# Column copies by VectorE and ScalarE for the eighth tile of odd groups in a GNN kernel

**Profile.** One profiled execution on the slowest core, in us unless ns is written; L12 is line 12 of the kernel. 1 busy time (PEld: TensorE's weight loads), 2 busy tenths in 40 slices (PEclk: granted clock), 3 DMA queues, 4 the chain that ended last, 5 costly groups with the idle time before them and its releaser, 6 DMA issues.

```text
span 6130.4 us, 52887 instructions
## 1 busy us (share of the span) xinstructions
PE 2826.7 (46%) x15486; PEld 2601.2 (42%) x15487; DVE 1491.3 (24%) x3168; ACT 428.4 (7%) x691; POOL 4496.8 (73%) x4806
## 2 busy tenths in 40 slices
PE   4333333333333434344444434458556555555565
PEld 3333333333333333333333333346555555555555
DVE  5111111111111111211211211224333333333333
ACT  3000000000000000000000000002111111111111
POOL 1677777777777677777777777757777777777776
PEclk9655655655555665665556566557877777778777
DMA  2211111111111111111111111114333333333332
GB/s 44 43 28 27 28 28 28 28 28 28 28 28 28 27 27 28 30 30 30 30 30 30 30 30 30 30 46 114 85 86 85 86 85 86 86 85 86 85 86 77
DMA packets 286385, 299.25 MB, mean 49 GB/s; under 512 B 134878, under 2 KB 185828, under 8 KB 286040
## 3 DMA queue, kind: packets, MB, share of 16 engines
q0 software_dynamic: 150048, 205.17, 15.6%
q1 hardware_dynamic: 135116, 93.13, 5.4%
q10 hardware_dynamic: 1168, 0.30, 0.0%
HBM read 274.19 MB, written 24.07 MB: 49 GB/s over the span
## 4 chain that ended last, share of the span: by engine, by line
POOL 67%; issue 23%; PE 4%; DMA 2%; DVE 2%; DVEq 1%; POOLq 1%; SPq 0%; ACT 0%; ACTq 0%
POOL gath L431 67%; PE ps_a L1094 3%; DMA gath<-conv_table,idx 2%; DVEq L292 1%; PE ps_z L1200 1%; DMA target_table<-hidden 0%; POOLq L437 0%; PE ps_z L1067 0%; DVE onehot L510 0%; PE ps_e L1189 0%; PE ps_z L1139 0%; DMA conv_table<-t_sb 0%; DVE onehot_t L570 0%; DVE idx L648 0%; POOLq L438 0%
## 5 line engine op out<-in xcount | busy, mean ns | idle before, releaser
L431 POOL DMA_INDIRECT gath<-conv_table,idx x3126 | 2950.9, 944 | 1000.4 <-issue 939.0
L1094 PE MATMUL ps_a<-onehot,gath 128*64 128x128 f32 x6252 | 1403.1, 418 | 2370.9 <-DMA gath<-conv_table,idx 2363.4
L1094 PEld LDWEIGHTS ps_a<-onehot,gath 128*64 128x64 f32 x6252 | 1269.1, 225 | 2492.6 <-issue 2207.5
L431 POOL DMA_INDIRECT gath<-source_table,idx x1563 | 1515.8, 970 | 509.4 <-issue 475.4
L1189 PE MATMUL ps_e<-b_win,onehot_t 128*128 128x128 f32 x3126 | 658.5, 396 | 813.5 <-DVE onehot_t L786 813.5
L1189 PEld LDWEIGHTS ps_e<-b_win,onehot_t 128*128 128x128 f32 x3126 | 610.3, 299 | 850.4 <-issue 457.3
L645 DVE TENSOR_TENSOR acc<-ps_a,acc 64x128 f32 (+1 forms) x588 | 166.1, 283 | 3165.0 <-PE ps_a L1094 3153.5
L637 DVE TENSOR_TENSOR onehot<-ps_a,rel_col 128x1024 f32<-128x1024 f32 x588 | 714.3, 1215 | 29.4 <-ACT acc L918 17.0
L798 DVE TENSOR_TENSOR hidden<-ps_e,gath 128x1024 f32<-128x1024 f32 x196 | 239.4, 1221 | 1259.3 <-DMA gath<-source_table,idx 1245.8
L1094 PE MATMUL ps_a<-onehot,hidden 128*128 128x128 f32 x3126 | 460.3, 310 | 1.8 <-ACT hidden L993 1.8
L1094 PEld LDWEIGHTS ps_a<-onehot,hidden 128*128 128x128 f32 x3126 | 454.4, 231 | 2.7 <-ACT hidden L993 2.7
(11 more groups left out here) (122 smaller groups left out, 871.2 us busy)
## 6 DMA issues: line engine op xcount, KB each, us to landing
rel_bc<-relative_targets_bf SPq DMA_DIRECT2D x196, 256.0 KB
gath<-conv_table,idx POOLq DMA_INDIRECT x3126, 2.4
gath<-source_table,idx POOLq DMA_INDIRECT x1563, 2.6
b_win<-target_table SPq DMA_DIRECT2D x196, 64.0 KB
source_table<-onehot_t SPq DMA_DIRECT2D x25, 256.0 KB, 2.4
target_table<-hidden SPq DMA_DIRECT2D x25, 256.0 KB, 2.5
conv_table<-t_sb SPq DMA_DIRECT2D x5, 640.0 KB, 7.9
conv_table<-t_sb SPq DMA_DIRECT2D x25, 128.0 KB, 2.0
```

Of the source, the lines that this page charges most:

```text
L431: pool.indirect_dma_start(out=gath[:, s, c, 0:width], out_offset=None, in_=table, in_offset=bass.IndirectOffsetOnAxis(ap=idx[:, s, c:c + 1 ...
L1094: last = pe.matmul(ps_a[0:lhs.shape[1], k, 0:W], lhs, onehot[:, k, c, :], start=(c == 0), stop=(c == n - 1))
```

**Old kernel.**

- time, median of 3 (lowest to highest): 6129.66 us (6129.59 to 6131.2)
- the profiled execution's own time: 6132.17 us
- its span: 6130.4 us
- busy: PE, PEld, DVE, ACT, POOL: 46%, 42%, 24%, 7%, 73%
- the chain that ended last, by engine: POOL 67%, issue 23%, PE 4%, DMA 2%, DVE 2%
- stretch 1000 to 2000 us (first convolution): busy PE, DVE, ACT, POOL: 381.17, 168.19, 7.56, 755.89 us
- stretch 2500 to 4000 us (second convolution): busy PE, DVE, ACT, POOL: 611.92, 290.43, 74.57, 1134.22 us
- stretch 4300 to 6000 us (edge pass): busy PE, DVE, ACT, POOL: 968.41, 568.82, 189.80, 1292.22 us

**Computes.**

```python
def gcn_conv(x, edge_index, W, b, num_nodes):
    # src, dst: the edges and one loop per node
    deg = jax.ops.segment_sum(jnp.ones_like(dst, dtype=x.dtype), dst, num_segments=num_nodes)
    dinv = jnp.where(deg > 0, jax.lax.rsqrt(deg), 0.0)
    norm = dinv[src] * dinv[dst]
    h = x @ W
    msg = h[src] * norm[:, None]
    return jax.ops.segment_sum(msg, dst, num_segments=num_nodes) + b

def _L0_gnn_ref(x, edge_index, W1, b1, W2, b2):
    h = jax.nn.relu(gcn_conv(x, edge_index, W1, b1, n))
    return jax.nn.relu(gcn_conv(h, edge_index, W2, b2, n))

def _L1_gnn_ref(x, edge_index, W1, b1, W2, b2):
    # edges and loops; D = 64, hidden 128
    edge_features = jnp.concatenate([x[src], x[dst]], axis=-1)
    h = jax.nn.relu(edge_features @ W1 + b1)
    edge_out = h @ W2 + b2
    agg = jax.ops.segment_sum(edge_out, dst, num_segments=n)
    return agg / jnp.clip(counts, 1.0)[:, None]

h = jnp.maximum(_layernorm(x, axis=-1), 0.0)
x = x + _L0_gnn_ref(h, edge_index, L0_gnn_W1, L0_gnn_b1, L0_gnn_W2, L0_gnn_b2)
h = jnp.maximum(_layernorm(x, axis=-1), 0.0)
x = x + _L1_gnn_ref(h, edge_index, L1_gnn_W1, L1_gnn_b1, L1_gnn_W2, L1_gnn_b2)
```

**Modification.** In the odd groups of the two convolution passes GpSimd gathers seven tiles instead of eight. The table of source rows is also kept transposed in SBUF (`u_cols`, in partitions 64 to 127 of `acc`, one column per node; ScalarE writes it when a pass starts). For the eighth tile SP loads the 128 source indices into one partition. VectorE and ScalarE each load 64 of them into registers and copy the 64 columns so addressed, one instruction of 64 x 1 elements each, into `cols`; half of the 64 in the step of one group, half in that of the next. TensorE transposes the 64 x 128 block into PSUM, and ScalarE copies it to `col_rows`, where the group's eighth matmul reads it. ScalarE's chunk work moves from a loop of its own into its loop over the groups, and some semaphores are merged. The diff, cut to its core:

```diff
@@ -26,6 +26,10 @@
 HG = DG // 2
 TABLE_PIECE = 5
 EARLY = 8
+COL_TILE = GT - 1
+COL_SLOTS = (1, 3, 5, 7)
...
         return LAST_TILES if isinstance(g, int) and g == G - 1 else GT
+
+    def has_columns(p, g, s):
+
+        return p in CONVS and s in COL_SLOTS and not (isinstance(g, int) and g >= G - 1)
+
+    def pool_tiles(p, g, s):
+
+        return COL_TILE if has_columns(p, g, s) else tiles(g)
+
+    def pool_count(p, g, s):
+
+        each = 16 * (COL_TILE if p in CONVS and s in COL_SLOTS else GT)
+        return uses(g, s, SLOTS) * each + 16 * pool_tiles(p, g, s)
+
+    def column_use(p, g, s):
+
+        return (CONVS.index(p) * COLS_EACH + uses(g, s, SLOTS) * len(COL_SLOTS) + COL_SLOTS.index(s))
+
+    def index_loads(p, g, s):
+
+        first, j = CONVS.index(p) * COLS_EACH, COL_SLOTS.index(s)
+        k = (first + j) % 2
+        return len([v for v in range(first + j) if v % 2 == k]) + uses(g, s, SLOTS) * (len(COL_SLOTS) // 2)
+
+    def column_buffer(p, s, n):
+
+        return (CONVS.index(p) * COLS_EACH + COL_SLOTS.index(s)) % n
 
     def uses(g, s, ring):
 
...
@@ -114,6 +147,10 @@
             (1024, (ROUNDS + 2) * SLOTS), (1280, G), (1536, 1), (1544, 1)))
         a_rows = onehot_t[:, :, :].rearrange("p k (c f) -> p k c f", f=H)[:, :, 0:CB, :]
         b_rows = hidden[:, :, 0:CB, :]
+        u_cols = acc[D:2 * D, :]
+        cols = hidden[D:2 * D, 0, 0:COL_BUFS, :]
+        col_idx = hidden[0:1, 1, 0:2, :].bitcast(I32)
+        col_rows = b_win[:, :, 0:D]
         sweep_rel = hidden[:, 1, :, :].rearrange("p c f -> p (c f)")
...
                                       "the table holds windows up to the group's greatest target")
+
+        def load_values(eng, row):
+            _, values = nc.values_load_multi_w_load_instructions(
+                row, engines=[eng.engine], min_val=0, max_val=N - 1,
+                skip_runtime_bounds_check_because="sources are nodes, at most N - 1")
+            return values
+
+        def copy_columns(eng, copy, p, g, s, first, n, copied, whole):
+
+            u, k, b = column_use(p, g, s), column_buffer(p, s, 2), column_buffer(p, s, COL_BUFS)
+            eng.wait_ge(col_idx_loaded[k], index_loads(p, g, s) * 16 + 16)
+            eng.wait_ge(cols_turned, u + 1)
+            eng.sem_inc(any_turn, 1)
+            for j, node in enumerate(load_values(eng, col_idx[0:1, k, first:first + n])):
+                last = copy(cols[:, b, first + j:first + j + 1], u_cols[:, bass.ds(node, 1)])
+            if whole:
+                last.then_inc(copied, 1)
+
+        def column_steps(eng, copy, p, start, n, copied):
+
+            half = n // 2
+            copy_columns(eng, copy, p, COL_SLOTS[0], COL_SLOTS[0], start, half, copied, False)
+            copy_columns(eng, copy, p, COL_SLOTS[0], COL_SLOTS[0], start + half, half, copied, True)
+
+            def step(g, s):
+                part = s % 2
+                ahead = 3 - part
+                g, s = g + ahead, (s + ahead) % SLOTS
+                if not isinstance(g, int) or g < G - 1:
+                    copy_columns(eng, copy, p, g, s, start + part * half, half, copied, part == 1)
+            return step
 
         def load_base(eng, g):
...
@@ -345,7 +412,19 @@
                 sp.wait_ge(rows_ready["conv2"], c + 1)
                 sp.dma_start(u_tab["conv2"][bass.ds(c * CN, CN), :].rearrange("(b p) d -> p b d", p=P),
                              t_sb[:, bass.ds(c * CB, CB), :]).then_inc(table_stored["conv2"], 16)
-            for_chunks(sp, store_table)
+            def load_columns(p):
+                def body(g, s):
+                    if not has_columns(p, g, s):
+                        return
+                    u, k = column_use(p, g, s), column_buffer(p, s, 2)
+                    sp.wait_ge(cols_by_dve, u + 1)
+                    sp.wait_ge(cols_by_act, u + 1)
+                    sp.dma_start(col_idx[0:1, k, :], src[bass.ds(g * GE + COL_TILE * P, P)].rearrange(
+                        "(a n) -> a n", a=1)).then_inc(col_idx_loaded[k], 16)
+                return body
+
+            for_groups(sp, load_columns("conv1"), {SLOTS - 1: lambda c, g: store_table(c, 0)})
+            late_chunks(sp, store_table)
 
             def store_chunk(table, rows, copied, stored):
...
@@ -361,9 +440,7 @@
             def store_sources(chunks, when):
                 for c in chunks:
                     store_source(c, c % 2, a_stored[when][c % 2])
-            with sp.If(is_ordered(sp) > 0):
-                with sp.Fori(0, AHEAD) as c:
-                    store_source(c, 0, a_stored_early)
+            for_groups(sp, load_columns("conv2"), {3: lambda c, g: store_source(c, 0, a_stored_early)}, BEHIND + 1)
             late_lists(sp, store_sources)
...
@@ -435,13 +512,13 @@
             def gather_pass(p, table, width):
                 def body(g, s):
                     pool.wait_ge(slot_ready[p], g + 1)
-                    pool.sem_inc(gather_turn, 1)
-                    gather_group(table, width, s, tiles(g), gathered[p][s])
+                    pool.sem_inc(any_turn, 1)
+                    gather_group(table, width, s, pool_tiles(p, g, s), gathered[p][s])
                 for_groups(pool, body)
 
                 def sweep_gather(g, n, j):
                     pool.wait_ge(sw[p]["staged"], n + 1)
-                    pool.sem_inc(gather_turn, 1)
+                    pool.sem_inc(any_turn, 1)
                     gather_group(table, width, 0, GT, sw[p]["gathered"])
                 sweep(pool, sweep_gather)
 
...
@@ -681,12 +758,14 @@
                 make_onehot(p, 0, 0)
                 dve.wait_ge(acc_started[p], 2 + CHUNKS)
                 dve.sem_inc(added[p], 2)
+                columns = column_steps(dve, dve.tensor_copy, p, 0, BY_DVE, cols_by_dve)
 
                 def body(g, s):
                     if not (isinstance(g, int) and g + 1 >= G):
                         make_onehot(p, g + 1, (s + 1) % 2)
                     add_window(p, g, s % 2, D)
                     stage_next(p, g, s)
+                    columns(g, s)
                 for_groups(dve, body, chunk)
                 sweep_sums(p, D)
 
...
@@ -915,16 +995,31 @@
 
                 def start_acc(c, k):
                     act.wait_ge(rows_turned[p], c + 1)
-                    act.activation(acc[0:D, bass.ds(c * CN, CN)], ps_e[0:D, k, 0:CN], ACT.Copy
+                    act.activation(acc[0:D, bass.ds(c * CN, CN)], ps_e[0:D, k, 0:CN], ACT.Copy)
+                    act.activation(u_cols[:, bass.ds(c * CN, CN)], ps_e[0:D, k, 0:CN], ACT.Copy
                                    ).then_inc(acc_started[p], 1)
                 for_chunks(act, start_acc)
 
+            def column_groups(p, chunk):
+                act.wait_ge(acc_started[p], CHUNKS + 2)
+                columns = column_steps(act, lambda out, col: act.activation(out, col, ACT.Copy), p,
+                                       BY_DVE, P - BY_DVE, cols_by_act)
+
+                def body(g, s):
+                    if has_columns(p, g + 1, (s + 1) % SLOTS):
+                        t = (s + 1) % SLOTS
+                        k = column_buffer(p, t, 2)
+                        act.wait_ge(cols_turned, column_use(p, g + 1, t) + COL_BUFS + 1)
+                        act.activation(col_rows[:, k, :], ps_e[:, k, 0:D], ACT.Copy).then_inc(col_rows_ready, 1)
+                    columns(g, s)
+                for_groups(act, body, chunk)
+
             start_from_own("conv1")
 
-            with act.If(is_ordered(act) > 0):
-                with act.Fori(0, AHEAD) as c:
-                    act.wait_ge(scaled["conv1"], c + 2)
-                    stage_chunk("conv1", c, D, c * SLOTS + BEHIND * SLOTS)
+            def stage_first(c, g):
+                act.wait_ge(scaled["conv1"], c + 2)
+                stage_chunk("conv1", c, D, g)
+            column_groups("conv1", {0: stage_first})
 
             start_from_own("conv2")
 
@@ -936,22 +1031,27 @@
             def copy_source(c, k, ps):
                 return act.activation(a_rows[:, k], ps.rearrange("p (b f) -> p b f", f=H), ACT.Copy)
 
-            with act.If(is_ordered(act) > 0):
-                with act.Fori(0, AHEAD) as c:
-                    stage_chunk("conv2", c, D, c * SLOTS + BEHIND * SLOTS)
-                    take_root(bass.ds(c * CB, CB), c + 2)
-                    act.wait_ge(shift_ready, c + 2)
-                    act.sem_inc(normalise_turn, 1)
-                    for j in range(CB):
-                        last = normalise(c * CB + j, chunk_sums[:, j * D:(j + 1) * D])
-                    last.then_inc(rows_ready["edge"], 1)
-                    act.wait_ge(rows_turned["edge"], c + 1)
-                    act.sem_inc(copy_turn, 1)
-                    act.activation(acc[0:D, bass.ds(c * CN, CN)], ps_z[0:D, 1, 0:CN], ACT.Copy)
-                    act.activation(chunk_sums[0:D, :], ps_z[0:D, 1, 0:CN], ACT.Copy).then_inc(h_copied, 1)
-                    act.wait_ge(a_ready, c + 1)
```

(86 more changed lines are left out.)

**Forecast.** The prediction took GpSimd's gathers to bound both convolution passes: 6130 - 242 for 194 gathers fewer + 20 for start-up gives about 5910 us, range 5885 to 6700.

**Outcome.** The edit saved 3.8% of the run time.

The changed kernel takes 5897.66 us (median; 5894.08 to 5900.17) against 6130.43 us before in the same comparison: ratio 0.9619, 95% interval 0.9602 to 0.9636. The span went from 6130.4 to 5898.0 us, 232.4 us less.

What follows compares the result with a forecast made beforehand.

Steps and rivals of the forecast that it cites:

- GpSimd sets the pace: Both convolution passes: GpSimd's gathers, 1.25 us from start to start, set the pace; 194 fewer save 242 us.
- A batch of 32 loads shares its round trip: VectorE's and ScalarE's index loads: 32 in one batch share the round trip; about 0.1 us left for load and address.
- the sign: Whole kernel, whether the change gains or loses time: faster 0.55, same 0.05, slower 0.40.
- the case in which loads don't share: Convolution groups: unshared loads, ScalarE columns at 0.36 us, 11.5 us a group, about 6700 us in all; slower 0.40.
- The columns fit into a group: Per 9.35 us group, 32 columns each: VectorE has 7.3 us left, 0.23 a column; ScalarE about 9.1 us, 0.28 a column.
- The rival that one of its copies would cost as much as a register-addressed normalisation did: ScalarE's columns at 0.36 us each, 11.5 us a group, part of the 6700 us case; slower 0.40.
- The start-up term: Second copy of the transposed table, 2 x 25 copies of 0.63 us, mostly hidden by gathers running ahead: 20 us added.

**Why the prediction was right, and which term was mis-sized.**

**The main cause.** The time fell by 232 us because GpSimd, which paces both convolution passes with one indirect gather every 1.25 us, has 194 gathers fewer to issue: 194 x 1.25 = 242 us. With those 194 gathers put back and all column work left in, the kernel took 6154.14 us beside 6145.96 us for the kernel before, and nothing was gained. With 31 of 32 columns left out and seven tiles kept, it took 5903.53 us, a ratio to the kernel before of 0.9607 beside 0.9619 with them, no difference that the intervals (0.0016 and 0.0017 to either side) can tell: the columns are hidden.

**GpSimd sets the pace, also after.** The prediction counted every gather that is left out as time saved. Right. The gathers of the convolutions spanned 168.9 to 4087.7 us before and 168.7 to 3851.4 us after, 236 us less, still at 0.94 us busy and 0.30 us of issue; GpSimd and issue hold 96% of the chain. Of GpSimd's 50.6 us of waits for a free slot, 50 stand before the first convolution and between the two; inside the passes VectorE never held it up.

**A batch of 32 loads shares its round trip.** The prediction assumed this, with no row for it, and said so; it is the step on which the sign hung. It holds: one value takes 0.32 us to load, 32 in one instruction 2.10 us on VectorE and 1.96 us on ScalarE, so 0.066 and 0.061 us each. With a load of its own for each index a column cost VectorE 0.46 us and the kernel 8864.31 us (one run), 44% more than the kernel before took on the same chip. So the case in which loads don't share, put at 6700 us, was priced far too low: it counted 0.36 us a column on ScalarE, and not the load and copy that follow each other on VectorE beside 2 us of other work, about 17 us a group. The price of one load could have been read before predicting: the view by tile lists register loads with their durations (306 ns median for the window address in the kernel before), where the timeline shows only idle time put down to "issue".

The Trainium skill's page "Runtime: NRT & Kernel Launch", section "Instruction fetch mechanics", states about 200 ns for each register even in a bulk load, and the page speaks of register loads from HBM. The loads priced here come from SBUF. If that figure held for SBUF as well, 32 loads would take 6.4 us and a group of VectorE 8.8 + 4.3 = 13.1 us (an estimate), slower than GpSimd; the trace shows 66 ns a value from SBUF, and the measurement decides.

**The columns fit into a group.** Right, and closely. The prediction gave VectorE 0.23 us for each column, load and copy; it used (2.20 + 4.06) / 32 = 0.196 us, 2.20 us for a load of 32 and 4.06 us for the copies. Its other work had been put at about 2 us a group and took, with the idle time in it, 2.5 us in the first convolution and 2.7 us in the second, so that a group takes it 8.8 and 8.9 us on average of the 9.36 us that a group lasts: some 0.5 us were to spare. Copying every column twice on VectorE took 5941.01 us (one run, 0.967 of the kernel before beside 0.9619); a group of the second convolution then lasted 9.62 us, and VectorE with its queue held 26% of the chain. ScalarE was given 0.28 us a column and used (2.01 + 3.51) / 32 = 0.17 us. The rival that one of its copies would cost as much as a register-addressed normalisation did, 0.36 us, was far off: 0.110 us. Those work on 128x64 elements with a scale and a bias addressed by registers as well; a plain 64x1 copy isn't priced by them.

**The start-up term was mis-sized.** 20 us were set down for the second copy of the transposed table and the first columns; the first convolution's gathers start at the same time as before (168.9 and 168.7 us), and the wait between the two convolutions grew from 16.77 to 18.36 us, 1.6 us. GpSimd runs up to eight groups ahead, and what TensorE, ScalarE and VectorE do at the start of a pass falls into that lead: the second convolution's gathers run from 2019.33 us on without a wait while ScalarE is still writing the two copies. The 18 us too many, less 8 us for two smaller terms that the prediction did not have, make up most of the difference between the 5910 us forecast and the 5898 measured. The smaller terms: the convolution gathers were 1.5 ns longer in the profiled run (2772.3 / 2932 against 2950.9 / 3126), 4.5 us in all, and the edge pass, which the change doesn't touch, took 3.5 us more (1994.4 against 1990.9 us). 242 - 1.6 - 4.5 - 3.5 = 232.4. That holds for the two profiled runs; the changed kernel's runs spread over 6 us, so that the last two terms are within its noise, and what made the gathers longer stays open.

**What to carry to other kernels.**

Where one engine is bound by the issue of many small gathers, moving a share of them to engines that wait anyway is worth the removed count times the pitch, as long as the other engines' step stays under the new pitch: work out that step (loads, copies, own work), as an average over a whole pass of the loop and not from one short step, and compare. Load register indices in one instruction for many, never one by one, and take the price of a load from the view by tile. A deep lead of the pacing engine hides start-up work, and it also hides a follower that is slightly too slow until the pass ends, so look for the lag there.

**What the runs showed of the hardware.**

- A register load from SBUF takes 0.30 to 0.32 us for one value and 2.10 us for 32 on VectorE (0.28 and 1.96 us on ScalarE).
- A register-addressed 64x1 copy shows 150 ns on VectorE and 198 ns on ScalarE, but starts 127 and 110 ns after the one before it. A second copy from the same register on VectorE adds only 30 ns.
- VectorE's fp32 copies inside SBUF, 12,416 of them and 1,578.5 us of busy time, left the gathers at 945.5 ns (944.0 before; 943.6 with 31 of 32 copies left out), and at 943.3 ns those 1,259 of them that ran for at least half of their time beside copies. The Trainium skill's page "SBUF — State Buffer", section "SBUF: two separate sides", states that such copies lock GpSimd out of a shared port while it writes descriptors. At one element a partition no such loss shows here; larger copies weren't run.
- The unrolled loops make a program of 107,243 instructions instead of 52,887: the instruction queue q14 moved 626 packets instead of 26, and VectorE idles about 3 us in front of a one-hot once every eight groups, put down to "issue". In 1,000 us of the first convolution that was 38.6 us in 13 waits, the longest 3.2 us. In each of the 42 such waits of more than 1.5 us in the convolutions a packet of q14 starts about 1 us after the wait has begun. With one column in place of 32 (59,131 instructions, 31 packets) the 13 waits come to 5.0 us, the longest 0.4 us. So the waits come with the longer code and with its fetches; that the fetch is what VectorE waits for is the likely reading and isn't shown by itself.
